# First-normalisation statistics taken one tile a step and rooted together with the second normalisation's

## The edit

Tiles 8 to 15 leave the batches. VectorE takes the statistics of one of them a step, and its aggregate is written beside that of the second normalisation of the same step. The GpSimd operations of that step then work on two columns (variance plus eps, power), and the offset, which took a negation and a product, is one operation with two scalars, one for each of the two normalisations. ScalarE reads scale and offset of tiles 8 to 15 from there. Only the first three batches are left.

```diff
@@ -373,7 +374,12 @@
         WARM_BANK, WARM_LATE = 5, 2
         G_AT, X0_AT = 4, NCH - 1
         X_CUTS = (0, 2, 4, NT)
-        S_CUTS = (0, 2, 4, 8, 12, NT)
+        S_CUTS = (0, 2, 4, X_PAIR)
+
+        def paired(i):
+
+            k = i + 6
+            return k if X_PAIR <= k < NT else None
 
         def rank_of(ph):
             n = (K1 if ph == 0 else NT) + 1
...
@@ -919,10 +925,14 @@
                 at_least(act, x_in[i % 2], (i // 2) * 16)
                 at_least(act, xt_mm, min(i - 1, X_PE))
                 at_least(act, nl_ok, i - 1 - X_PE)
-                act.wait_ge(rstd1, 4 * sum(i >= c for c in S_CUTS[:-1]))
                 src = x_all[:, i] if i < 2 else xbuf[:, i % 2]
-                act.activation(xnb[:, i % 2], src, ACT.Identity, bias=nmr_all[:, i:i + 1],
-                               scale=rstd_all[:, i:i + 1]).then_inc(xn_ok, 1)
+                if i < X_PAIR:
+                    act.wait_ge(rstd1, 4 * sum(i >= c for c in S_CUTS[:-1]))
+                    offset, scale = nmr_all[:, i:i + 1], rstd_all[:, i:i + 1]
+                else:
+                    act.wait_ge(rstd_ok, i - 5)
+                    offset, scale = nmr2[:, i % 2, 1:2], rstd2[:, i % 2, 1:2]
+                act.activation(xnb[:, i % 2], src, ACT.Identity, bias=offset, scale=scale).then_inc(xn_ok, 1)
 
             def norm_high(i):
 
...
@@ -950,8 +960,8 @@
                 act.wait_ge(rstd_ok, i + 1)
                 stored(act, i - 2)
                 at_least(act, xn2t_mm, i - 1)
-                act.activation(xn2b[:, i % 2], x1b[:, i % 2], ACT.Identity, bias=nmr2[:, i % 2:i % 2 + 1],
-                               scale=rstd2[:, i % 2]).then_inc(xn2_ok, 1)
+                act.activation(xn2b[:, i % 2], x1b[:, i % 2], ACT.Identity, bias=nmr2[:, i % 2, 0:1],
+                               scale=rstd2[:, i % 2, 0:1]).then_inc(xn2_ok, 1)
 
             def exp(i):
                 act.wait_ge(sub_ok, 3 * i + 3)
...
@@ -1002,8 +1012,8 @@
                     normalise2(n - LAG_XN2)
                 if n == W_STEP:
                     act.wait_ge(b_mm, NCH)
-                if n == W_STEP + (4 * EARLY - 4 - W_PRE) // 2:
-                    act.wait_ge(stat1_ok, len(S_CUTS) - 1)
+                if on_w(n) and w_place(w_at(n)) < 4:
+                    act.wait_ge(stats1, NT - 3 if w_place(w_at(n)) == 0 else NT)
                 if n == NT - 1:
                     gate_copy(n - LAG_G)
                 if on_w(n):
...
@@ -1162,6 +1172,7 @@
 
             def stats1_of(i0, i1):
                 for i in range(i0, i1):
+                    at_least(dve, mv_ok, i - 9)
                     dve.bn_stats(st_all[:, i % 4], x_all[:, i, :]).then_inc(stats1, 1)
 
             def aggregate1(g):
...
@@ -1236,13 +1247,16 @@
                 dve.wait_ge(st_ok, i + 1)
                 at_least(dve, xn2_ok, i - 1)
                 at_least(dve, rstd_ok, i - 1)
-                dve.bn_aggr(mv2[:, i % 2], st6[:, i % 2]).then_inc(mv_ok, 1)
+                if paired(i):
+                    dve.wait_ge(stats1, paired(i) + 1)
+                    dve.bn_aggr(mv2[:, i % 2, 1], st_all[:, paired(i) % 4])
+                dve.bn_aggr(mv2[:, i % 2, 0], st6[:, i % 2]).then_inc(mv_ok, 1)
 
             def normalise2(i):
                 dve.wait_ge(rstd_ok, i + 1)
                 stored(dve, i - 2)
                 at_least(dve, xn2t_mm, i - 1)
-                dve.tensor_scalar(xn2b[:, i % 2], x1b[:, i % 2], mv2[:, i % 2, 0:1], rstd2[:, i % 2], ALU.subtract,
+                dve.tensor_scalar(xn2b[:, i % 2], x1b[:, i % 2], mv2[:, i % 2, 0, 0:1], rstd2[:, i % 2, 0:1], ALU.subtract,
                                   ALU.mult).then_inc(xn2_ok, 1)
 
             def logits(i):
...
@@ -1452,11 +1466,8 @@
                     stats1_of(6, 8)
                     aggregate1(2)
                     dve.wait_ge(bc_in, 32)
-                for g in (3, 4):
-                    if n in (4 * g - 9, 4 * g - 8):
-                        stats1_of(4 * g + 2 * (n - 4 * g + 9) - 4, 4 * g + 2 * (n - 4 * g + 9) - 2)
-                    if n == 4 * g - 8:
-                        aggregate1(g)
+                if X_PAIR <= n + 4 < NT:
+                    stats1_of(n + 4, n + 5)
                 if on(n, LAG_G):
                     logits(n - LAG_G)
                     pick(n - LAG_G)
...
@@ -1668,21 +1679,22 @@
 
             def rstd(i):
                 pool.wait_ge(mv_ok, i + 1)
-                late = i >= N2_ACT
-                pool.tensor_tensor(ve2[:, i % 2], mv2[:, i % 2, 1:2], eps[:], ALU.add).then_inc(ve_ok, 1)
-                if not late:
-                    at_least(pool, xn2_ok, i - 1)
-                    pool.tensor_scalar(nmr2[:, i % 2:i % 2 + 1], mv2[:, i % 2, 0:1], -1.0, None, ALU.mult).then_inc(nm_ok, 1)
+                par, w = i % 2, 2 if paired(i) else 1
+                pool.tensor_tensor(ve2[:, par, 0:w], mv2[:, par, 0:w, 1], eps[:].to_broadcast([P, w]), ALU.add).then_inc(ve_ok, 1)
                 pool.wait_ge(ve_ok, i + 1)
-                mm = pool.tensor_tensor(rstd2[:, i % 2], ve2[:, i % 2], mhalf[:, 0:1], ALU.pow)
-                if late:
+                at_least(pool, xn2_ok, i - 1)
+                if paired(i):
+                    pool.wait_ge(xn_ok, paired(i) - 1)
+                mm = pool.tensor_tensor(rstd2[:, par, 0:w], ve2[:, par, 0:w], mhalf[:, 0:w], ALU.pow)
+                if i >= N2_ACT:
                     mm.then_inc(rstd_ok, 1)
                 else:
                     mm.then_inc(pow_ok, 1)
                     pool.wait_ge(pow_ok, i + 1)
-                    pool.wait_ge(nm_ok, i + 1)
-                    nm = nmr2[:, i % 2:i % 2 + 1]
-                    pool.tensor_tensor(nm, nm, rstd2[:, i % 2], ALU.mult).then_inc(rstd_ok, 1)
+                    for kind in range(w):
+                        nm = pool.tensor_scalar(nmr2[:, par, kind:kind + 1], mv2[:, par, kind, 0:1], rstd2[:, par, kind:kind + 1],
+                                                -1.0, ALU.mult, ALU.mult)
+                    nm.then_inc(rstd_ok, 1)
 
             def norm_low(i):
 
...
@@ -1702,8 +1714,6 @@
                     w_low(2)
                     rstd_first(2)
                     w_low(W_PRE - 1)
-                if n in (5, 9):
-                    rstd_first(n // 4 + 2)
                 if on_w(n):
                     w_low(w_at(n))
                 if n == NT - 1:
```

More of the change, by code:

```diff
@@ L53 @@
 NF2 = NF - NF1
+X_PAIR = 8
 FAR = 65536.0
@@ L94, in build @@
         gate_sb = sb("gate_sb", [P, KD, E9], F32)
[L95 to L98, removed]
+        mv_all = sb("mv_all", [P, X_PAIR, 2], F32)
+        rstd_all = sb("rstd_all", [P, X_PAIR], F32)
+        nmr_all = sb("nmr_all", [P, X_PAIR], F32)
+        nmr2 = sb("nmr2", [P, 2, 2], F32)
         st_all = sb("st_all", [P, 4, 6], F32)
@@ L106, in build @@
         stage = sb("stage", [P, SLOTS, QC], F32)
-        WORK = 37328
+        WORK = 37360
         work = sb("work", [P, WORK], mybir.dt.uint8)
@@ L173, in build @@
         st6, o = view(work, o, [2, 6], F32)
-        mv2, o = view(work, o, [2, 2], F32)
-        ve2, o = view(work, o, [2, 1], F32)
-        rstd2, o = view(work, o, [2, 1], F32)
+        mv2, o = view(work, o, [2, 2, 2], F32)
+        ve2, o = view(work, o, [2, 2], F32)
+        rstd2, o = view(work, o, [2, 2], F32)
         assert o <= WORK, o
@@ L277, in build @@
         xn2t_mm, xn2t_ok, gate_mm, lg_ok = (sem(n) for n in ("xn2t_mm", "xn2t_ok", "gate_mm", "lg_ok"))
-        rt, nm_ok, pow_ok = sem("rt"), sem("nm_ok"), sem("pow_ok")
+        rt, pow_ok = sem("rt"), sem("pow_ok")
         N2_ACT = NT - 3
```

## The program it belongs to

```python
# x: (2, 1024, 256) = 16 tiles of 128 tokens; 16 heads of 64; 77 keys
x = x + attention(layernorm(x), ctx, mask)    # cross-attention, softmax over 77 keys
x = x + experts(layernorm(x))                 # 9 experts, top 2 of sigmoid scores, hidden 704
def layernorm(x):                             # no learned scale or offset
    m = mean(x, -1); v = var(x, -1)
    return (x - m) / sqrt(v + 1e-5)
```

## Where the time went without the edit

| what | us |
|---|---|
| measured, median of three | 423.17 |
| profiled execution, its own time | 423.7 |
| its span | 421.8 |
| busy: TensorE, VectorE, ScalarE, GpSimd | 401.4, 273.0, 252.8, 254.8 |
| GpSimd, one step without a batch (weight residue at 100.56 to the one at 108.96) | 8.40 |
| VectorE, one bn_stats (L1233); one bn_aggr (L1239) | 0.42; 0.17 |
| VectorE idle before the logits of a step (L1250 at 160.12) | 1.01 |

### Profiler output for the unedited kernel

One profiled execution on the slowest core, in us unless ns is written; L12 is line 12 of the kernel. 1 busy time (PEld: TensorE's weight loads), 2 busy tenths in 40 slices (PEclk: granted clock), 3 DMA queues, 4 the chain that ended last, 5 costly groups with the idle time before them and its releaser, 6 DMA issues.

```text
span 421.8 us, 10095 instructions
## 1 busy us (share of the span) xinstructions
PE 401.4 (95%) x3150; PEld 302.7 (72%) x3150; DVE 273.0 (65%) x670; ACT 252.8 (60%) x444; POOL 254.8 (60%) x227
## 2 busy tenths in 40 slices
PE   7999999989989999889999999999999999999991
PEld 6767676767867777776677777777777777777771
DVE  0777979979899888987988854444444444444330
ACT  3759889899989996623655444444444444444430
POOL 6436689999999999353244544545444444454242
PEclk9999999999999999989999999999999999999997
DMA  7993286678757876345889879989978998889843
GB/s 206 331 367 116 69 220 179 174 211 219 218 170 207 206 208 201 103 120 145 158 132 139 148 121 124 150 141 141 140 143 139 128 144 153 143 136 142 121 72 37
DMA packets 113584, 67.73 MB, mean 161 GB/s; under 512 B 88064, under 2 KB 106880, under 8 KB 113536
## 3 DMA queue, kind: packets, MB, share of 16 engines
q1 hardware_dynamic: 105856, 56.60, 59.9%
q0 software_dynamic: 7680, 10.49, 16.0%
HBM read 36.23 MB, written 9.96 MB: 110 GB/s over the span
## 4 chain that ended last, share of the span: by engine, by line
PE 45%; issue 17%; DMA 14%; POOL 11%; DVE 6%; POOLq 4%; ACT 2%; SPq 1%; DVEq 0%; ACTq 0%
PE ps L839 13%; DMA out_rows<-work,idx_all 9%; PE ps L639 7%; PE ps L669 7%; PE ps L859 6%; POOL w_all L1662 4%; POOLq L1738 3%; POOL work L1729 3%; PE ps L652 2%; DMA w_all<-in_wv 2%; POOL work L1667 2%; PE ps L576 2%; PE ps L635 1%; PE ps L541 1%; DMA w_all<-in_wk 1%
## 5 line engine op out<-in xcount | busy, mean ns | idle before, releaser
L839 PE MATMUL ps<-w_all,work 128*128 x960 | 150.2, 313 | 0.7 <-DVE work L1467 0.5
L839 PEld LDWEIGHTS ps<-w_all,work 128*128 128x128 f16 x960 | 93.3, 98 | 47.3 <-issue 1.2
L1750 POOL DMA_INDIRECT out_rows<-work,idx_all x40 | 64.0, 1600 | 101.4 <-ACT work L1098 93.2
L1537 DVE SCALAR_TENSOR_TENSOR work<-ps,work 128x352 f32<-128x352 f32 x80 | 41.2, 523 | 66.1 <-PE ps L839 66.0
L859 PE MATMUL ps<-w_all,work 128*128 x681 | 80.8, 273 | 0.0
L859 PEld LDWEIGHTS ps<-w_all,work 128*128 128x128 f16 x681 | 66.2, 98 | 11.0 <-issue 0.4
L1662 POOL TENSOR_TENSOR w_all<-stage,w_all 128x1088 f16<-128x1088 f32 x31 | 70.0, 2259 | 6.0 <-ACT w_all L937 5.8
L1083 ACT ACTIVATE work<-work 128x704 f16<-128x704 f32 x39 | 30.8, 790 | 62.2 <-DVE work L1537 62.2
L1077 ACT ACTIVATE work<-ps 128x352 f32<-128x352 f32 x80 | 36.7, 462 | 51.8 <-PE ps L839 51.7
L1729 POOL DMA_INDIRECT work<-xn_rows,idx_all x40 | 41.4, 1034 | 29.9 <-issue 10.2
L639 PE MATMUL ps<-w_all 128*128 128x462 f16 (+1 forms) x288 | 57.4, 336 | 0.0
(11 more groups left out here) (161 smaller groups left out, 532.0 us busy)
## 6 DMA issues: line engine op xcount, KB each, us to landing
stage<-in_wt SPq DMA_DIRECT2D x36, 544.0 KB, 4.2
work<-in_x SPq DMA_DIRECT2D x30, 128.0 KB, 2.4
out_rows<-work SPq DMA_DIRECT2D x18, 128.0 KB, 2.7
xn_rows<-work SPq DMA_DIRECT2D x18, 128.0 KB, 2.5
w_all<-in_x SPq DMA_DIRECT2D x1, 1536.0 KB, 13.8
work<-work SPq DMA_TRANSPOSE x78, 3.6
w_all<-in_wq SPq DMA_DIRECT2D x4, 256.0 KB, 6.7
w_all<-in_wv SPq DMA_DIRECT2D x2, 512.0 KB, 7.6
```

What stands on the lines that cost most here:

```text
L839: mm = pe.matmul(ps[:, c, 0:half], xt[:, t % 2, block, :], weights(wbase + off, half), start=(k == 0 and n == 0), stop=(k == KD - 1 and n ...
L1537: dve.scalar_tensor_tensor(out=sg[:, t % 2, cols], in0=ps[:, 2 + c, 0:HID // 2], scalar=1.0 / SP_W, in1=sg[:, t % 2, cols], op0=ALU.mult, ...
L1750: pool.indirect_dma_start(out=acc, out_offset=bass.IndirectOffsetOnAxis(ap=idx_all[:, t:t + 1], axis=0), in_=yb[:, t % 2], in_offset=None, ...
```

## Measured

New time over old: 0.9964, so close to no change.

The changed kernel took 422.2 us, the median of 22 runs (421.12 to 424.6), where the kernel before took 423.75 beside it (22 runs, 422.66 to 426.14). The ratio is 0.9964, 95% interval 0.9947 to 0.998: faster by 1.5 us, where 2.5 had been forecast.

A forecast was written before the change was run, and what follows sets the result against it. Attention was taken as a loop over four nearly full engines, TensorE slowest at 8.64 us a step against GpSimd's 8.40. Removing two batches was to save TensorE 1.3 and 1.2 us, together 2.5, giving 420.7 us, range 419.7 to 422.2.

The forecast's parts named there:

- GpSimd's two batches held up TensorE: Attention, 55 to 165 us: two batches of roots, 1.91 us of GpSimd each, make TensorE wait; removing them gains 2.5 us.
- one gap in the chain: TensorE's two steps across the second batch took 18.60 us where two plain ones take 17.28: 1.3 us lost.
- two waits of ScalarE: In attention ScalarE waited 2.9 us for GpSimd in two waits, the longer of 1.8 us.
- the longer wait of ScalarE: ScalarE's 1.8 us wait for GpSimd in attention, of which the first batch was given 1.2 us of TensorE.
- the price of the paired operations: Eight attention steps on GpSimd: 0.25 us more each, 2.0 us in all; its step becomes about 8.65 us, level with TensorE's.
- The negation that was saved: GpSimd's paired steps: the negation that used to fill the wait for the sum is gone; counted within 0.25 us a step.
- A step without a pair: GpSimd's attention steps on one column only: each was to get 0.15 us shorter.
- That the gain would reach the end: The feed-forward stage starts when attention ends and is unchanged, so the 2.5 us gain reaches the end.
- The forecast time of 420.7 us: Whole kernel: 420.7 us after a 2.5 us gain, range 419.7 to 422.2, chance of faster 0.85.
- The way in which the change could have been slower: Longer root chain or added VectorE work stretches eight steps by 0.5 us: 4 us lost against 2.5, 424.7 us; slower 0.05.

## Looking back

### Why the gain was 1.5 us and not 2.5

**That GpSimd's two batches held up TensorE, and that taking them away would be the gain, was right.** With VectorE's part of the change alone and the batches kept, nine attention steps took 80.83 us, as before (80.81), and the time did not move (ratio 1.002, 0.9992 to 1.0048). With the batches gone and no root of its own for tiles 8 to 15, the nine steps took 77.81 us: the batches cost TensorE 3.00 us, not the 2.5 that was worked out from one gap in the chain and two waits of ScalarE. The second batch cost the 1.3 us that the gap had shown; the first, to which the longer wait of ScalarE had given 1.2, cost 1.7 (in the kernel before, the two steps from 79.08 to 98.09 us took 19.01, where two took 17.30 without batches).

**The term that was mis-sized is the price of the paired operations.** It was put at 0.25 us a step, which would have brought GpSimd's step level with TensorE's at about 8.65 us and cost nothing. It is 0.40 (8.80 us for a paired step, 8.40 for a plain one before), and that is what the forecast had wrong:

- The power on two columns takes 0.70 us, as estimated.
- The two offsets are two operations, 0.45 us from start to start of what follows, where one product took 0.15. This adds 0.30; the forecast names no second product.
- The negation that was saved had run while the sum ended. Without it the power still starts 0.26 to 0.29 us after the sum (0.33 to 0.35 before). A step without a pair was expected to get 0.15 us shorter and did not: 8.42 us against 8.40, since its one product with two scalars takes 0.22 to the start of the next operation, where the plain product took 0.15.

**Main cause of the measured outcome:** the change takes 3.00 us of waiting for GpSimd's batches off TensorE and puts 0.91 back, because the paired GpSimd operations make GpSimd's step, at 8.80 us, longer than TensorE's 8.64, so GpSimd sets the pace. TensorE pays for it in six of the nine steps: the first three still take 8.64 on average. The nine take 78.72 us in the changed kernel, 80.81 before, and 77.81 when the second product alone is left out and GpSimd's step is 8.57 us. That kernel took 420.59 us, ratio 0.9916 (0.9903 to 0.9929), where the change has 0.9964 (0.9947 to 0.998); the 0.91 us explain less than half of that distance. With GpSimd's step at 8.41 us the nine steps also took 77.81: below TensorE's own 8.64 us a shorter GpSimd step is worth nothing.

**By what way TensorE follows GpSimd.** In the changed kernel VectorE's cap of the logits, a tensor_scalar on 128x9 elements, takes 0.80 to 0.82 us in seven steps running, where it took 0.17 in several steps of the kernel before, and it ends with GpSimd's weight residue. VectorE's timeline in the kernel before, one such step:

```profile
107.15 0.17 DVE L1256 TENSOR_SCALAR lg<-lg 128x9 f32<-128x9 f32 x1
```

and in the changed kernel:

```profile
114.12 0.17 DVE L1264 TENSOR_TENSOR lg<-ps,gb_b 128x9 f32<-128x9 f32 x1
114.32 0.81 DVE L1270 TENSOR_SCALAR lg<-lg 128x9 f32<-128x9 f32 x1
...
115.53 1.42 DVE L1220 TENSOR_REDUCE work<-work 128x16 f32<-128x1232 f32 x1
```

It ends at 115.13 us; GpSimd's residue ran from 112.83 to 115.10. VectorE's sums, splits and residual come after it, and TensorE's projection waits for the residual, in eight steps for up to 0.3 us. With the cap left out TensorE ran at 8.60 to 8.71 us a step while GpSimd took 8.80, but a late transfer of x cost that run 0.9 us, so that its nine steps took 78.77, and its ratio of 0.9951 (0.9931 to 0.997) does not part the two readings. The late transfer itself was issued behind one that waits for GpSimd, a second way that was not tested. The way through the cap is seen in the traces, then, and not proved by the time. The section on who interferes with whom in the page "SBUF — State Buffer" of the Trainium skill says that a tensor_scalar can enter a mode in which it takes the port pair that VectorE shares with GpSimd, and that the engine that comes second is fully blocked until the first is done. The trace agrees: 0.81 us in place of 0.17, and the ends 0.03 us apart.

**That the gain would reach the end was nearly right.** Of 2.09 us, 1.70 were left at the first expert matmul (187.78 for 189.48). The difference was lost in the last steps of attention: from the end of the nine steps to the last turn of the probabilities the changed kernel took 25.02 us (149.14 to 174.16), the kernel before 24.58 (151.28 to 175.86), of which 0.28 are a longer wait of TensorE for VectorE before one projection (1.61 for 1.33). From that turn to the first expert matmul both took 13.62 us, at the same granted clock of 0.87. That the clock was the same in these two executions was luck: the kernel with VectorE's part alone took 12.47 there, at 1.00, and the one without roots of its own for tiles 8 to 15 took 15.19, at 0.78. The measured gain is 1.5 us.

**The forecast time of 420.7 us** also stood on 423.17 us, a median of three runs; 22 runs gave 423.75 for the same kernel. That is 0.6 us of the distance between 420.7 and 422.2; the gain is the other 0.9.

**The way in which the change could have been slower**, all engines within a few tenths and each of eight steps stretched by 0.5 us, was the right mechanism at a third of its size: 0.16 us a step over 8.64, and in six steps. Against it stood the batches, which were worth 0.5 us more than forecast. The two errors partly cancel, which is luck: in the nine steps 3.00 less 0.91 is 2.09, only 0.4 short of the 2.5.

### What to carry to other kernels

When work of one engine is folded into the steps of another, compare the new step of each engine with the longest one in the loop, to the tenth of a microsecond: here GpSimd, 0.24 us below the limit, could have taken 0.24 us for nothing, and every tenth above it is paid in every step once the lag between the engines is used up, here after three steps. Count small operations by the distance from start to start, and count those that ran in the shadow of a wait as free: taking them away gains nothing. Two batches that held their engine for 3.8 us in all, and cost the loop 3.00, were cheaper to spread, by 2.1 us. And measure a change to one stage inside that stage: here the stretch between its last turn and the next stage took from 12.47 to 15.19 us, at granted clocks from 1.00 down to 0.78.

### What the runs showed of the hardware

- A power of GpSimd on 128 partitions took 0.55 us on one column, 0.70 on two and 1.04 on four; a product with two scalars on one column 0.27, and two in a row 0.45 from the first start to the next operation's.
- A tensor_scalar of VectorE on 128x9 elements, of 0.17 us, took up to 1.94 us when it started 0.35 us after a GpSimd operation of 2.26 us; it ended with it (117.71 and 117.68 us, in the kernel before). A tensor_tensor on as many elements, with one input in PSUM, started at 115.57 us during the same GpSimd operation and took 0.17.
- After TensorE had waited 1.95 us before the second expert tile, 12 matmuls took 3.19 us, where they took 1.96 after a wait of 0.16 us; the granted clock from 193 to 203 us was 0.83 and 1.00. But after a wait of 2.09 us, in the kernel with VectorE's part alone, they also took 1.96, at 1.00: a wait of this length brought the lower of the clock's two levels (1.2 and 2.4 GHz) in one execution and not in the other.
- The same matmuls at the end of attention took 12.47 us at a mean granted clock of 1.00, 13.62 at 0.87 and 15.19 at 0.78 (kernel with VectorE's part alone, kernels before and after, kernel without roots of its own for tiles 8 to 15).
